# Starting a banded attention inside the projection block before it, and folding the residual into the block after it

**Profile.** How to read it: one execution, slowest core, us unless ns; L and a number is a source line. 1 busy time by engine, 2 the same in 40 slices (tenths; PEclk the granted TensorE clock), 3 DMA queues, 4 the chain that set the end, 5 groups by cost and what they waited for, 6 DMA issues and landing times. The chain is left out here.

```text
span 868.5 us, 18292 instructions; the slowest of 8 cores (855.6 to 868.5 us)
## 1 busy us (share of the span) xinstructions
PE 752.4 (87%) x6665; PEld 436.4 (50%) x6665; DVE 611.2 (70%) x1064; ACT 567.5 (65%) x1129; POOL 288.5 (33%) x467
## 2 busy tenths in 40 slices
PE   4699999999996367799999999999659859999857
PEld 2463333333334235465555556555437647777645
DVE  3577887887815638788888888893157737888834
ACT  4648877777884352699889888988435534555411
POOL 1550000000000064345545545532001257777400
PEclk9899999999998676899999999999869969999969
DMA  2211453554200354667677667752000142222100
GB/s 62 96 52 39 141 118 116 165 168 125 69 15 1 110 148 122 176 177 217 174 189 215 190 175 219 192 138 52 1 24 10 37 100 57 60 59 54 29 1 6
DMA packets 118898, 88.96 MB, mean 102 GB/s; under 512 B 22481, under 2 KB 106425, under 8 KB 118809
## 3 DMA queue, kind: packets, MB, share of 16 engines
q1 hardware_dynamic: 114665, 86.50, 35.9%
q10 hardware_dynamic: 4144, 1.30, 0.7%
HBM read 56.18 MB, written 31.23 MB: 101 GB/s over the span
## 5 line engine op out<-in xcount | busy, mean ns | idle before, releaser
L1310 DVE TENSOR_REDUCE l_att_negmax<-psum 128x1 f32<-128x1024 f32 x128 | 156.7, 1225 | 46.3 <-PE psum L1218 46.2
L1366 ACT ACTIVATE l_att_probsT<-psum 128x512 f32<-128x512 f32 x256 | 148.7, 597 | 39.7 <-PE psum L1240 38.0
L758 DVE TENSOR_REDUCE l_att_negmax<-psum 128x1 f32<-128x1024 f32 x128 | 156.7, 1225 | 4.4
L821 ACT ACTIVATE l_att_probsT<-psum 128x512 f32<-128x512 f32 x156 | 94.3, 607 | 14.4 <-PE psum L618 13.9
L1240 PE MATMUL psum<-l_att_qb,l_att_kb 75*128 75x512 bf16 x256 | 97.5, 384 | 0.5 <-ACT l_att_probsT L1366 0.3
L756 DVE TENSOR_TENSOR psum<-psum,l_att_bias 128x256 f32<-128x256 f32 (+1 forms) x128 | 52.5, 410 | 43.6 <-PE psum L594 23.5
L1256 PE MATMUL psum<-l_att_probsT,l_att_v 128*32 128x256 f32 x1024 | 81.6, 391 | 0.3 <-issue 0.2
L1218 PE MATMUL psum<-l_att_ka,l_att_qa 72*128 72x512 bf16 x256 | 76.5, 380 | 0.6 <-ACT l_h L1043 0.6
L2564 ACT ACTIVATE l_probs<-psum,l_negmax 128x1024 f32<-128x1024 f32 x32 | 35.6, 1114 | 59.6 <-DVE l_negmax L2443 59.6
L833 ACT ACTIVATE l_att_windows<-psum,l_att_negmax 128x256 f32<-128x256 f32 (+1 forms) x128 | 60.2, 470 | 17.2 <-DVE l_att_negmax L758 17.1
L609 PE MATMUL psum<-ident,l_att_windows 128*128 128x128 f32 x256 | 58.5, 290 | 4.0 <-ACT l_att_probsT L821 2.2
(11 more groups left out here) (406 smaller groups left out, 1623.0 us busy)
## 6 DMA issues: line engine op xcount, KB each, us to landing
l_att_bias<-l_bias_scratch SPq DMA_DIRECT2D x32, 512.0 KB, 6.9
l_band_scratch<-l_att_windows SPq DMA_DIRECT2D x128, 80.0 KB, 3.7
l_bias_scratch<-l_att_bias_rows SPq DMA_DIRECT2D x16, 512.0 KB, 6.4
l_att_band<-l_band_scratch SPq DMA_DIRECT2D x16, 512.0 KB, 5.2
l_bias_scratch<-l_fill SPq DMA_DIRECT2D x8, 384.0 KB
l_band_scratch<-l_fill SPq DMA_DIRECT2D x8, 384.0 KB
l_att_qa<-l_q_dram SPq DMA_DIRECT2D x16, 144.0 KB
l_att_ka<-l_k_dram SPq DMA_DIRECT2D x16, 144.0 KB
```

What stands on the lines that cost most here:

```text
L758: nc.vector.tensor_reduce(negmax[head % 2][:, u:u + 1], flat, AX.X, ALU.max, negate=True).then_inc(maxed, 1)
L821: nc.scalar.activation(probsT[n % NP][:, half * CH:(half + 1) * CH], turned_bank[half], ACT.Exp).then_inc(probs_ready[half], 1)
L1310: nc.vector.tensor_reduce(negmax[j][:, u:u + 1], score_bank[s % 2].rearrange("p a n -> p (a n)"), AX.X, ALU.max, negate=True).then_inc(max ...
L1366: nc.scalar.activation(probsT[s % NP][:, h * CH:(h + 1) * CH], turned_bank[h], ACT.Exp).then_inc(probs_ready[h], 1)
```

**Old kernel.**

| | us |
|---|---|
| median of 3 runs | 865.31 |
| all three | 861.28, 865.31, 912.2 |
| the profiled execution's own time | 870.21 |
| its span, slowest core | 868.5 |
| spans of the cores | 855.6 to 868.5 |
| PE, DVE, ACT, POOL busy | 752.4, 611.2, 567.5, 288.5 |
| granted clock by core | 0.930 to 0.940 |

**Task.**

```python
xn = _layernorm(x, axis=-1)
idx = clip(arange(S)[None, :] - arange(S)[:, None], -64, 64) + 64
rk, rv = embK[idx], embV[idx]
q, k, v = (proj(W, b) for W, b in ((Wq, bq), (Wk, bk), (Wv, bv)))   # x @ W.T + b, 16 heads of 8
logits = einsum('bhqd,bhkd->bhqk', q, k) + einsum('bhqd,qkd->bhqk', q, rk)
w = softmax(logits, axis=-1)
out = einsum('bhqk,bhkd->bhqd', w, v) + einsum('bhqk,qkd->bhqd', w, rv)
s = out.transpose(0, 2, 1, 3).reshape(B, S, 128) @ Wo.T + bo
h = (xn - mean) * rsqrt(var + 1e-5) * ln_gamma + ln_beta            # _L1_ffn_ref
z = silu(h @ w1 + fc1_bias) @ w2 + fc2_bias                         # 128 -> 512 -> 128
g = _silu(xn + 0.5 * z)
x = x + s * g
```

**Patch.** It does six things.

- A new class holds the tiles and semaphores that the projection block and the attention block now share, so that the projection block also loads the queries of heads 0 and 1 and the keys of head 0, makes and stores the bias rows of heads 0 and 1, and issues the skewed loads of head 0. It also sets GpSimd's constants and works out the network's variances.
- ScalarE makes both halves of the first key variant before the second, and the embedding stack is stored in 3 transfers, not 9.
- The network's turns and expanding products go from ahead of the first step into steps 0 to 6, its contracting products into steps 5 to 12, and the switch to Exp's table into step 7.
- The bias rows of head 2 go from steps 0 and 1 to steps 4 and 5.
- GpSimd fills head 0's bias before it spreads head 1's.
- The output projection's block also multiplies by the gate and adds the residual, half by half; the block for it is gone, and the four register loads that its placement needs stand first.

```diff
-    def store_steps(self, sp, drams):
-
-        for n, (side, b, chunks) in enumerate(self.halves):
+    def store_steps(self, sp, drams, which):
+
+        for n in which:
+            side, b, chunks = self.halves[n]
...
+class BandEarly:
...
+    def load_query(self, sp, head):
+        j = head % self.NQS
+        sp.dma_start(self.q[j][0:STACK, :], query_stack(self.q_dram, head)).then_inc(self.q_loaded[j], 16)
+
+    def load_keys(self, sp, head):
+        j = head % self.NKS
+        for k, dram in ((self.k_first, self.k_drams[0]), (self.k_last, self.k_drams[1])):
+            sp.dma_start(k[j][0:STACK, :], key_stack(dram, head * DH)).then_inc(self.k_loaded[j], 16)
+
+    def store_bias(self, sp, head):
+        sp.dma_start(self.rel["bias_rows"][head % 2], self.bias_rows[head % self.NR][:, :, :]).then_inc(self.bias_stored[head % 2], 16)
+
+    def load_first_skewed(self, sp, half):
+        us = slice(4 * half, 4 * half + 4)
+        sp.dma_start(self.first_skewed[:, us, :], self.rel["bias_skewed"][0][:, us, :]).then_inc(self.bias_loaded[half], 16)
+
+    def bias_products(self, pe, head, x):
+        side = self.c.psum[:, 7, :]
+        for y in range(4):
+            u = 4 * x + y
+            last = self.nc.tensor.matmul(side[:, y * P:(y + 1) * P], self.q[head % self.NQS][0:STACK, u * P:(u + 1) * P],
+                                         self.rel["embk"], start=True, stop=True)
+        last.then_inc(self.side_made, 1)
+
+    def keep_bias(self, act, head, x):
+        side = self.c.psum[:, 7, :].rearrange("p (u x) -> p u x", u=4)
+        self.nc.scalar.activation(self.bias_rows[head % self.NR][:, 4 * x:4 * x + 4, :], side, ACT.Copy).then_inc(self.side_freed, 1)
+
+    def first_products(self, pe):
+
+        for n in range(2 * self.FIRST):
+            head, x = divmod(n, 2)
+            if x == 0:
+                pe.wait_ge(self.q_loaded[head], 16)
+            after(pe, self.side_freed, n)
+            self.bias_products(pe, head, x)
+
+    def first_keeps(self, act):
+        for n in range(2 * self.FIRST):
+            act.wait_ge(self.side_made, n + 1)
+            self.keep_bias(act, *divmod(n, 2))
+
+    def helper_steps(self, pool):
+        nc = self.nc
+        for j in range(self.NKS):
+            for k in (self.k_first, self.k_last):
+                nc.gpsimd.memset(k[j][2 * QUAD:self.FULL, :], 1.0).then_inc(self.helpers_made, 1)
+        pool.wait_ge(self.helpers_made, 2 * self.NKS)
+        nc.gpsimd.memset(self.none[:, :], 0.0).then_inc(self.helpers_made, 1)
+        nc.gpsimd.memset(self.below[:, :], 1.0).then_inc(self.helpers_made, 1)
+        pool.wait_ge(self.helpers_made, 2 * self.NKS + 2)
+        nc.gpsimd.affine_select(out=self.below[:, :], in_=self.below[:, :], compare_op=ALU.is_gt, fill=0.0,
+                                base=0, pattern=[[-1, P]], channel_multiplier=1).then_inc(self.helpers_made, 1)
+        nc.gpsimd.tensor_copy(self.ident[:, :], self.c.ident[:, :]).then_inc(self.helpers_made, 1)
+        for j in range(2):
+            nc.gpsimd.memset(self.v[j][:, :, :, :], 0.0).then_inc(self.v_started, 1)
+        pool.wait_ge(self.v_started, 2)
+        for j in range(2):
+            nc.gpsimd.memset(self.v[j][:, :, :, DH:DH + 1], 1.0).then_inc(self.v_started, 1)
+        pool.wait_ge(self.v_started, 4)
+        pool.wait_ge(self.helpers_made, 2 * self.NKS + 4)
+
+    def variance_steps(self, dve, stats):
+        nc = self.nc
+        for t in range(NT):
+            nc.vector.bn_stats(stats[:, t, :], self.c.xn[:, t, :]).then_inc(self.ffn_stat, 1)
+        dve.wait_ge(self.ffn_stat, NT)
+        for t in range(NT):
+            nc.vector.bn_aggr(self.mv[:, t, :], stats[:, t, :]).then_inc(self.ffn_aggr, 1)
+        dve.wait_ge(self.ffn_aggr, NT)
+        nc.vector.tensor_scalar(self.rstd[:, :], self.mv[:, :, 1], EPS, None, ALU.add).then_inc(self.ffn_var, 1)
...
-def attention_band_phase(c, tag, q_dram, k_drams, vh, heads_out, rel, ffn):
+def attention_band_phase(c, tag, early, vh, heads_out, rel, ffn):
...
+        up_bank = [turned_bank[0], turned_bank[1]], [turned_bank[0], out_bank]
+        ffn_steps = {0: ["turn 0"], 1: ["turn 1", "up 0 0", "up 0 1"], 2: ["up 0 2", "up 0 3"], 3: ["up 1 0"], 4: ["up 1 1"],
+                     5: ["up 1 2", "down 0 0"], 6: ["up 1 3"], 7: ["down 0 1"], 8: ["down 0 2"], 9: ["down 0 3"],
+                     10: ["down 1 0", "down 1 1"], 11: ["down 1 2"], 12: ["down 1 3"]}
...
-                    head = 2 if x == n else None
+                    head = 2 if n == 4 + x else None
...
-            query(0)
-            query(1)
-            keys(0)
+            skew_bias(1)
+            keys(1)
             query(2)
-            store_bias(0)
-            keys(1)
-            skew_bias(0)
-            store_bias(1)
-            skew_bias(1)
...
-            for k in [k for pair in zip(k_first, k_last) for k in pair]:
-                nc.gpsimd.memset(k[2 * QUAD:FULL, :], 1.0).then_inc(k_ones, 1)
-            pool.wait_ge(k_ones, 2 * NKS)
             for j in range(NW):
                 nc.gpsimd.memset(windows[j][:, 0, 0:EDGE], NOWHERE).then_inc(edges_cleared, 1)
                 nc.gpsimd.memset(windows[j][:, UT - 1, BAND - EDGE:BAND], NOWHERE).then_inc(edges_cleared, 1)
-            nc.gpsimd.memset(none[:, :], 0.0).then_inc(helpers_made, 1)
-            nc.gpsimd.memset(below[:, :], 1.0).then_inc(helpers_made, 1)
-            pool.wait_ge(helpers_made, 2)
-            nc.gpsimd.affine_select(out=below[:, :], in_=below[:, :], compare_op=ALU.is_gt, fill=0.0,
-                                    base=0, pattern=[[-1, P]], channel_multiplier=1).then_inc(helpers_made, 1)
-            nc.gpsimd.tensor_copy(ident[:, :], c.ident[:, :]).then_inc(helpers_made, 1)
-            for j in range(2):
-                nc.gpsimd.memset(v[j][:, :, :, :], 0.0).then_inc(v_started, 1)
-            pool.wait_ge(v_started, 2)
-            for j in range(2):
-                nc.gpsimd.memset(v[j][:, :, :, DH:DH + 1], 1.0).then_inc(v_started, 1)
-            pool.wait_ge(helpers_made, 3)
             spread_bias(0)
-            spread_bias(1)
             fill_bias(0, 0)
             fill_bias(0, 1)
+            spread_bias(1)
...
-            for x in range(4):
-                chore("bias", x // 2, x % 2)
-            for g in range(NC):
-                ffn_turn(g)
-            for g in range(NC):
-                for m in range(FK):
-                    ffn_expand(g, m)
-            pe.wait_ge(ffn_turn_kept, NC)
+            def ffn_work(kind, g, m=0):
+                if kind == "turn":
+                    ffn_turn(int(g))
+                elif kind == "up":
+                    ffn_expand(int(g), int(m))
+                else:
+                    ffn_contract(int(g), int(m))
...
-                if DOWN <= n < DOWN + 4 * NC:
-                    ffn_contract(*divmod(n - DOWN, 4))
+                for work in ffn_steps.get(n, ()):
+                    ffn_work(*work.split())
...
-                for t in range(NT):
-                    nc.vector.bn_stats(stats[:, t, :], c.xn[:, t, :]).then_inc(ffn_stat, 1)
-                dve.wait_ge(ffn_stat, NT)
-                for t in range(NT):
-                    nc.vector.bn_aggr(mv[:, t, :], stats[:, t, :]).then_inc(ffn_aggr, 1)
-                dve.wait_ge(ffn_aggr, NT)
-                nc.vector.tensor_scalar(rstd[:, :], mv[:, :, 1], EPS, None, ALU.add).then_inc(ffn_var, 1)
-                dve.wait_ge(ffn_root, 1)
...
-                    if n == DOWN + 4 * g + 5:
+                    if n == (10, 13)[g]:
...
-            act.wait_ge(ffn_var, 1)
-            nc.scalar.activation(rstd[:, :], rstd[:, :], ACT.Sqrt).then_inc(ffn_root, 1)
-            for x in range(4):
-                keep_chore("bias", x // 2, x % 2)
-            for g in range(NC):
-                act.wait_ge(ffn_turned, g + 1)
-                nc.scalar.activation(hT[:, g * CH:(g + 1) * CH], score_bank[0][:, g, :], ACT.Identity, scale=ffn["gamma"], bias=ffn["beta"])\
-                    .then_inc(ffn_turn_kept, 1)
-            for g in range(NC):
-                for m in range(FK):
+            def ffn_keep(kind, g, m=0):
+                g, m = int(g), int(m)
+                if kind == "turn":
+                    act.wait_ge(ffn_turned, g + 1)
+                    nc.scalar.activation(hT[:, g * CH:(g + 1) * CH], turned_bank[g], ACT.Identity, scale=ffn["gamma"], bias=ffn["beta"])\
+                        .then_inc(ffn_turn_kept, 1)
+                elif kind == "up":
                     act.wait_ge(ffn_up, FK * g + m + 1)
-                    nc.scalar.activation(hidden[g][m], turned_bank[m % 2], ACT.Silu, bias=ffn["b1"][:, m:m + 1]).then_inc(ffn_up_kept, 1)
-            nc.scalar.activation(table[:, :], c.ident[:, 0:1], ACT.Exp).then_inc(exp_table, 1)
+                    nc.scalar.activation(hidden[g][m], up_bank[g][m % 2], ACT.Silu, bias=ffn["b1"][:, m:m + 1]).then_inc(ffn_up_kept, 1)
+
             for n in STEPS:
```

(143 more changed lines are left out.)

59 lines of the change are left out of this document (33 added, 26 removed).

**Forecast.** The prediction took a chain of transfers, not an engine, to bound the kernel where the change acts. From 865.3 us it took 6.5 for the start and 4.2 for the layer's end: 854.6, predicted as 855, range 848 to 861.

**Outcome.** New time over old: 0.9923, so faster.

The changed kernel takes 858.21 us (median of 8 runs, 856.27 to 862.81) where the kernel before takes 865.07 us (median of 8): a ratio of 0.9923, 95% interval 0.9893 to 0.9952. The profiled execution took 862.81 us; its slowest core spans 861.1 us, before 868.5 us.

A forecast was written before the change was run, and what follows sets the result against it.

The forecast's parts named there:

- The start: Projection block into attention: queries loaded early put the first bias product 8 us earlier, the first tile near 316, 11 us earlier.
- The price of the interleaved network: Attention's first steps: expanding products between the scores stall about 3 us in step 2, then cost some 2.1 us a step.
- From there the lead is kept: Attention from tile 9: VectorE and the transfers pace the tiles as before, so the 6.5 us gain stays.
- The end of the layer: Output projection, gate and residual: register loads first, first half under the second half's matmuls; residual ends 4.2 us earlier.
- The way to the other side: Early attention steps in lockstep at about 3.9 us each: tile 9 7 us late, kernel about 868 us.
- the start's share of 6.5 us: Attention at tile 9: begins near 337.5 instead of 343.96, the early start's gain after the interleaved network's cost.

**Why the prediction was right in sign and range, and which of its terms were mis-sized.**

The forecast was 854.6 us, 10.7 less than before; the changed kernel takes 858.2, 6.9 less. The main cause of the 6.9 us is twofold, in nearly equal parts. The merged residual takes 3.8 us off the way from the output projection's bias add to the next norm (10.0 to 6.2 us, mean of 8 cores); alone, it shortened the median span of cores with a granted clock of 0.928 or more (high-clock cores) by 3.3 us. The early start and its new order are worth about 4 us: with them alone these cores' span fell by 3.8 us and the ratio was 0.9952 (0.9904 to 1.0000). That the interval reaches 1.0000 leaves the size of this part open. The profiles do not settle it: the last tile of the attention began 4.3 us earlier in the changed kernel (300.8 against 305.1 us, from the projection block's start), but with the residual merged and the attention left as it was it began at 301.3 on the high-clock cores of that one execution.

- **The start: right.** The forecast was a first bias product near 299.5, a block end near 309.5 and a first tile near 316. Measured on the slowest core: 298.06, VectorE's next instruction at 309.62, and 315.89. Over all cores the lead at tile 0 was 10.5 us, against 11 forecast.
- **The price of the interleaved network: the step that was mis-sized.** The prediction allowed a stall of 3 us in step 2 and then 2.1 us a step, and so a lead of 6.5 us at tile 9. It was 2.0 us, and 0.7 at tile 13. The stall was 4.1 us: from tile 1 to tile 2 the kernel took 5.8 us instead of 1.7, since two expanding products at half clock (3.78 us at a granted clock of 0.50; single ones after 326 us took 1.0 to 1.1) stood behind a turned input that ScalarE kept only after tile 0's maximum. From tile 2 to tile 9 a step took 2.5 us, not 2.1. And one wait in it was not seen at all: the first exponential of the part ahead of the band moved from step 5 to step 7, GpSimd masks it before it fills head 1's bias, and tile 8 waited 3.22 us for that fill, since the masking began when it did before (336.77 us, before 336.99). With the fill put first, tile 8 began 2.7 us earlier and tile 24 3.2 us earlier than in the changed kernel (high-clock cores), and those cores spanned 9.1 us less than in the kernel before; the time of that kernel as a whole is not shown to be shorter (ratio 1.0001, 0.9923 to 1.0079). With the turn of the input put earlier, tile 2 began 2.9 us earlier, but tile 13 0.8 us later.
- **"From there the lead is kept": wrong, in both directions.** It shrank by another 1.3 us from tile 9 to 13. Then it grew from 0.7 to 3.6 us by tile 24, because the kernel before waits there for transfers (head 4's queries 2.6 us, a band 1.3 us on its slowest core) and the changed one does not. The prediction took this stretch as equal in both. On two of eight cores of the changed kernel, the slowest among them, a wait for queries came back one head later (2.18 us, and tiles 24 to 32 in 23.0 us instead of 16.4). With the early start but the network's old order the waits between tiles 13 and 24 were back (21.4 to 26.7 us, against 21.1). With the residual merged, no early start, and head 4's query load moved earlier, the wait for it went, but waits for the band (up to 2.5 us) and for the next head's queries (up to 1.7 us) stood there. Why the spread order avoids these waits stays open. That its slower steps give the transfers more time does not explain it alone: with the fill put first tile 13 was reached 3.2 us sooner, and still tiles 13 to 24 took 21.0 to 21.2 us.
- **The end of the layer: right.** Forecast 4.2 us, measured 4.2 on the slowest core of each kernel and 3.8 in the mean. Ahead of the gate's product VectorE had been idle for 3.30 us, with the start of a block and four register loads in them; both now fall in the block before, whose first bias add waits for TensorE anyway. What the loads alone cost was not measured.
- **The way to the other side, lockstep steps of 3.9 us that would have made the kernel slower, did not come.** From tile 0 to tile 9 a step took 2.8 us in the mean (25.0 us over 9), where it had been 1.8.

The sum came out within its range because the start's share of 6.5 us was too large by only about 2.5. By the prediction's own mechanism, a lead kept from tile 9 on, the share would have been 2.0 us; that it was about 4 is luck, since the waits behind tile 13 that fell away were not in the prediction.

**What to carry to other kernels.**

A lead won at the start of a pipeline of in-order streams is worth what is left of it at the first tile that is paced steadily: follow it tile by tile through every engine's queue, the helper's (here GpSimd) too. When work is moved later on one engine, look at what stands behind it in the queue of the engine that waits for it; here one fill behind one masking held one tile back by 3 us, and swapping them gave these back. Where the slowest of several cores counts, look at the waits for transfers on every core: here they left one stretch and stood in the next on two of eight cores. Register loads and small elementwise tails belong in the block before, under its matmuls: that was the cheapest half of the gain.

**What the runs showed of the hardware.**

VectorE's norm of 8 tiles of 128 by 128 took 2.13 us in the norm block, where GpSimd was idle, and 4.54 us in the kernel before and 4.74 us in the changed one, where GpSimd was busy for nearly all or most of it (4.64 of 4.70 us, and 3.92 of 5.10 us). The changed kernel took GpSimd's constants out of this stretch without making the norm faster, since the spread and fill of the bias came in their place; in the projection block one cast of 1024 columns, now beside them (GpSimd busy for 1.53 of 1.59 us), took 1.59 us where the next one, with GpSimd idle, took 0.69. The rows, of the changed kernel's VectorE:

```profile
278.53 2.13 DVE L144 TENSOR_SCALAR xn<-x,l_norm_mv,l_norm_rstd 128x128 f32<-128x128 f32 x8
...
293.56 1.59 DVE L208 CAST l_k_first_parts<-l_k_firstT 128x1024 bf16<-128x1024 f32 x1
...
297.57 0.69 DVE L208 CAST l_k_last_parts<-l_k_lastT 128x1024 bf16<-128x1024 f32 x1
```

The same cast in the kernel before, where GpSimd was idle in that stretch:

```profile
295.82 0.69 DVE L208 CAST l_k_first_parts<-l_k_firstT 128x1024 bf16<-128x1024 f32 x1
```

The Trainium skill, "GPSIMD Engine Reference", section "Specifications", says that GpSimd shares its SBUF interfaces with VectorE and contends with VectorE's instructions in a two-port mode or with two SBUF inputs. The stretched norm and cast fit that if they ran in such a mode, which no trace here shows. A tensor_tensor of 1024 columns with two SBUF inputs was not stretched: 1.23 us at 288.83, beside GpSimd's memsets, and 1.22 us at 296.32 with GpSimd idle. For the norm, no run here took GpSimd's work away to isolate it.
